# Two chained cross-attentions on 8 cores: row statistics of the layer-0 output on ScalarE, and new orders of work

**Profile.** The page is one execution under the profiler, slowest core; times in us unless marked ns, Lnnn a source line. Parts: engine busy times, 40 slices in busy tenths (PEclk is TensorE's granted clock), DMA queues, the critical chain, the costliest instruction groups (busy, mean ns, idle before and its releaser), DMA issues.

```text
span 68.3 us, 1402 instructions; the slowest of 8 cores (67.6 to 68.3 us)
## 1 busy us (share of the span) xinstructions
PE 62.3 (91%) x434; PEld 58.1 (85%) x434; DVE 53.5 (78%) x191; ACT 38.5 (56%) x124; POOL 26.4 (39%) x44
## 2 busy tenths in 40 slices
PE   4999397999999999999999999999999999999900
PEld 4999295899899998989999999999999899999700
DVE  0084269999859999999999796999999985688830
ACT  0713029597999799989793186006032596892200
POOL 5204040564474599992269596105540000000000
PEclk9999999999999999999999999999999999999998
DMA  0968999999999850000000000000000000000763
GB/s 1 260 104 183 304 303 290 342 294 284 294 302 305 266 230 29 0 0 0 10 0 0 0 0 0 0 0 0 0 0 0 14 0 0 0 0 0 270 233 111
DMA packets 3990, 7.56 MB, mean 111 GB/s; under 512 B 400, under 2 KB 1680, under 8 KB 3984
## 3 DMA queue, kind: packets, MB, share of 16 engines
q1 hardware_dynamic: 3552, 6.70, 31.9%
q10 hardware_dynamic: 432, 0.79, 4.8%
HBM read 6.44 MB, written 1.05 MB: 110 GB/s over the span
## 4 chain that ended last, share of the span: by engine, by line
PE 70%; DVE 12%; DMA 10%; issue 1%; POOL 1%; SPq 1%; DVEq 0%
PE bank L622 22%; DMA X<-in_all 10%; PE bank L615 6%; PE bank L617 6%; PE bank L616 6%; PE bank L721 4%; PE bank L752 4%; PE bank L765 4%; PE bank L822 3%; PE bank L793 3%; PE bank L805 3%; PE bank L816 3%; DVE X L1198 2%; PE bank L758 2%; DVE prob L1110 2%; DVE nmax L1128 2%
## 5 line engine op out<-in xcount | busy, mean ns | idle before, releaser
L622 PE MATMUL bank<-xT,A 128*128 128x256 f32 x32 | 7.8, 382 | 0.0
L393 ACT ACTIVATE xT<-bank 128x512 f32<-128x512 f32 x7 | 4.2, 604 | 6.2 <-PE bank L793 6.2
L622 PEld LDWEIGHTS bank<-xT,A 128*128 128x128 f32 x32 | 5.8, 190 | 0.8
L303 POOL TENSOR_TENSOR rstd<-wide_var,nhalf 128x4 f32<-128x4 f32 x4 | 4.1, 1031 | 5.5 <-DVE wide_var L1033 5.5
L299 POOL TENSOR_TENSOR rstd<-wide_var,nhalf 128x2 f32<-128x2 f32 x4 | 2.9, 719 | 7.9 <-DVE wide_var L1017 7.9
L503 ACT ACTIVATE prob<-bank,nmax 128x128 f32<-128x128 f32 x16 | 5.6, 367 | 0.5 <-DVE nmax L1128 0.4
L629 PE MATMUL bank<-zeros 128*128 128x128 f32 x22 | 4.7, 395 | 1.0 <-POOL zeros L279 1.0
L615 PE MATMUL bank<-Fhi,hi 128*128 128x258 f32 x16 | 5.3, 333 | 0.0
L629 PEld LDWEIGHTS bank<-zeros 128*128 128x128 f32 x22 | 4.5, 305 | 1.0 <-POOL zeros L279 1.0
L393 ACT ACTIVATE probT<-bank 128x256 f32<-128x256 f32 (+1 forms) x7 | 3.2, 479 | 3.6 <-PE bank L758 2.9
L307 POOL TENSOR_TENSOR orstd<-out_var,nhalf 128x2 f32<-128x2 f32 x4 | 2.8, 705 | 5.9 <-DVE out_var L1157 5.9
(11 more groups left out here) (149 smaller groups left out, 194.0 us busy)
## 6 DMA issues: line engine op xcount, KB each, us to landing
YV<-in_all SPq DMA_DIRECT2D x4, 256.0 KB, 9.8
X<-in_all SPq DMA_DIRECT2D x3, 256.0 KB, 9.6
value_w<-in_all SPq DMA_DIRECT2D x2, 384.0 KB, 10.8
out<-X SPq DMA_DIRECT2D x3, 256.0 KB, 2.5
row<-in_all SPq DMA_DIRECT2D x1, 640.0 KB, 14.0
WqT<-in_all ACTq DMA_DIRECT2D x2, 257.0 KB, 7.7
turned<-in_all SPq DMA_DIRECT2D x1, 512.0 KB, 14.6
Y1T<-in_all SPq DMA_DIRECT2D x1, 512.0 KB, 15.2
```

What stands on the lines that cost most here:

```text
L303: pool.tensor_tensor(rstd[g][:, PER:STATS], wide_var[g][:, PER:STATS], nhalf[:], ALU.pow).then_inc(yv_rooted, 1)
L393: act.activation(dst, src, ACT.Copy, scale=scale).then_inc(s, 1)
L622: last = pe.matmul(dst, lhsT, rhs, start=(k == 0), stop=(k == len(terms) - 1))
```

**Starting point.**

| what | value |
|---|---|
| median of 3 runs | 70.31 us (70.11 to 70.41) |
| the profiled execution | 70.43 us, span of its slowest core 68.3 us |
| spans of the 8 cores | 67.6 to 68.3 us |
| TensorE busy | 62.3 us, 91% of the span |
| VectorE busy | 53.5 us, 78% |
| ScalarE busy | 38.5 us, 56% |
| GpSimd busy | 26.4 us, 39% |
| share of TensorE in the chain that ended last | 70%, VectorE 12%, DMA 10% |
| TensorE's idle time by releaser | 1.1 us for WqT, 1.0 for the zeros, 0.5 for xn |
| row statistics of O on VectorE | 8 of 415 ns, 3.0 us; 8 aggregates, 1.0 us; 4 epsilon additions, 0.7 us |
| granted TensorE clock | 1.000 or 0.997 on every core |

**Task.**

```python
def _cma(x1, x2, ...):                       # twice: x2 = ctx_512 (a), x2 = fside (v)
    x1n = _ln(x1, ln1_g, ln1_b)
    x2n = _ln(x2, ln2_g, ln2_b)
    q, k, v = x1n @ Wq + bq, x2n @ Wk + bk, x2n @ Wv + bv
    attn = softmax(einsum('bqe,bke->bqk', q, k) * e ** -0.5)
    return einsum('bqk,bke->bqe', attn, v) @ Wo + bo

output = out_a + out_v + text                # layer 0; text is x [64,128,256]
residual = output
output = _ln(output, ln_g, ln_b) @ fc_W + fc_b
x = output + residual
# layer 1: keys and values from ctx_512 [64,128,128]
Q, K, V = x @ Wq + bq, key @ Wk + bk, key @ Wv + bv
weights = softmax(einsum('bqh,bkh->bqk', Q, K) * scale)
return x + einsum('bqk,bkh->bqh', weights, V) @ Wo + bo
```

**Change tried.** The variance of O's rows is taken on ScalarE in two passes: `sum_out` sums the row (scaled to minus the mean over 16), `square_out` sums the squares of the difference. GpSimd adds epsilon ahead of the root. Beside that, `copy_M`, `make_C(0)` and the copies of yvT go to ScalarE; fside's normalisation, `copy_values(1)`, `copy_W1`, `low_W(0)`, copies of x1T(0), x1T(1) and of prob1T(1..3) go to VectorE; the bias step of each group changes between VectorE and GpSimd; three of the eight `key_bias` steps go to ScalarE. Nearly all banks and all four orders are new. The loads and stores are as they were.

```diff
+            def sum_out(g):
+                act.wait_ge(o_added, g + 1)
+                for b in range(PER):
+                    last = act.activation(summed[:, b, :], O[g][:, b, :], ACT.Copy, scale=-DQ ** -1.5,
+                                          accum_out=out_mean[g][:, b:b + 1])
+                last.then_inc(out_averaged, 1)
+
+            def square_out(g):
+                act.wait_ge(out_averaged, g + 1)
+                if g > 0:
+                    act.wait_ge(out_squared, g)
+                for b in range(PER):
+                    last = act.activation(squares[:, b, :], O[g][:, b, :], ACT.Square, scale=DQ ** -0.5,
+                                          bias=out_mean[g][:, b:b + 1], accum_out=out_spread[g][:, b:b + 1])
+                last.then_inc(out_squared, 1)
...
             def root_out(g):
-                pool.wait_ge(out_widened, 2 * g + 2)
+                pool.wait_ge(out_squared, g + 1)
+                pool.tensor_tensor(out_var[g][:], out_spread[g][:], eps[:], ALU.add).then_inc(out_widened, 1)
+                pool.wait_ge(out_widened, g + 1)
                 pool.tensor_tensor(orstd[g][:], out_var[g][:], nhalf[:, 0:PER], ALU.pow).then_inc(out_scaled, 1)
```

The end of ScalarE's list:

```diff
             exps(3)
-            high_ctx(1)
-            copy_W1()
+            sum_out(0)
+            square_out(0)
+            sum_out(1)
             copy_biases()
-            high_F()
             copy_probT(3)
             high_o(0)
-            high_ctx(2)
-            high_o(1)
+            high_F()
             high_ctx(3)
-            copy_x1T(0)
-            high_o(2)
-            copy_t1(0)
-            copy_x1T(1)
+            high_o(1)
+            key_bias(0, 0)
+            key_bias(0, 1)
+            square_out(1)
+            sum_out(2)
+            square_out(2)
+            sum_out(3)
+            high_o(3)
+            square_out(3)
+            key_bias(3, 0)
+            copy_x1T(2)
             copy_t1(1)
             exps1(0, 0)
...
```

TensorE's list, at its start, its middle and its end:

```diff
             warm_clock(8, bank[7][:, 0:128])
             keys(0)
             turn_b1()
-            warm_clock(3, bank[7][:, 0:128])
+            warm_clock(4, bank[7][:, 0:128])
+            turn_x(0)
             multiply_A(0)
-            turn_x(0)
             keys(1)
             turn_A(0)
             turn_x(1)
             multiply_A(1)
+            multiply_M()
+            turn_A(1)
             queries(0, 0)
-            turn_A(1)
-            multiply_M()
...
+            project(0)
+            project(1)
+            turn_o(0)
+            context(2)
+            pe.wait_ge(exp_done, 4)
             turn_biases()
-            project(0)
-            turn_probs(2)
+            turn_probs(3)
             layer1_offsets()
-            project(1)
-            turn_probs(3)
-            pe.wait_ge(W1_ready, 1)
-            turn_o(0)
-            pe.wait_ge(bias_ready, 1)
-            context(2)
             turn_o(1)
             context(3)
+            project(2)
             fc(0, 0)
             fc(0, 1)
-            project(2)
+            turn_o(2)
             project(3)
...
             project1(1, 0)
             project1(1, 1)
+            project1(2, 0)
             context1(3)
-            project1(2, 0)
             project1(2, 1)
             project1(3, 0)
             project1(3, 1)
```

The end of VectorE's list:

```diff
+            copy_prob1T(2)
+            invert_sums1(1)
+            finish(0, 0)
             invert_sums1(2)
-            finish(0, 0)
-            copy_ctx1(2)
             finish(0, 1)
+            copy_prob1T(3)
+            invert_sums1(3)
             finish(1, 0)
             finish(1, 1)
-            invert_sums1(3)
             finish(2, 0)
             finish(2, 1)
             finish(3, 0)
             finish(3, 1)
```

More of the change, by code:

```diff
@@ L42 @@
 BO, LNG_ROW, LNB_ROW, BV1_ROW, NROW = 0, 2, 3, 4, 5
-B1_BANK, M_BANK, W1_BANK, C1_BANK, WR_BANK, MEAN_BANK, BIAS_BANK = 1, 4, 2, 7, 4, 6, 3
-K_BANK = (0, 4)
-A_BANK = (2, 7)
+B1_BANK, M_BANK, W1_BANK, C1_BANK, WR_BANK, MEAN_BANK, BIAS_BANK = 0, 1, 4, 5, 2, 5, 3
+K_BANK = (1, 4)
+A_BANK = (3, 7)
 AT_BANK = (5, 2)
[L49 to L65, removed]
+V_BANK = (5, 3)
+W_BANK = (6, 0)
+XT_BANK = (2, 6, 1, 2)
+YVT_BANK = (7, 0, 1, 3)
+T_BANK = (3, 4, 5, 7)
+S_BANK = (2, 7, 5, 3)
+PT_BANK = (1, 2, 7, 0)
+CT_BANK = (6, 1, 7, 4)
+PROJ_BANK = (0, 6, 3, 1)
+OT_BANK = (1, 6, 7, 0)
+X1T_BANK = (4, 4, 3, 1)
+T1_BANK = (6, 6, 4, 2)
+P1T_BANK = (7, 1, 7, 4)
+C1T_BANK = (4, 2, 1, 2)
+FC_BANK = ((0, 2), (5, 3), (2, 1), (7, 5))
+S1_BANK = ((0, 2), (3, 5), (6, 0), (3, 5))
+PROJ1_BANK = ((6, 0), (3, 7), (5, 6), (0, 1))
+R1_SCALAR = ((0, 0), (0, 1), (3, 0))
+R1_VECTOR = ((1, 0), (1, 1), (2, 0), (2, 1), (3, 1))
 def build(nc, x, yv, y1T, rows, wk, wqT, values_w, layer1_keys_w, layer1_values_w, fc_w, turned_w, out):
@@ L167, in build @@
         A_turned = sem("A_turned")
-        A_ready = [sem(f"A_ready{a}") for a in range(2)]
+        A_ready = sem("A_ready")
         c_ready = sem("c_ready")
@@ L194, in build @@
         ctx_normed = [sem(f"ctx_normed{g}") for g in range(NG)]
-        fside_normed = [sem(f"fside_normed{g}") for g in range(NG)]
+        fside_normed = sem("fside_normed")
         xT_ready, xT_copied = sem("xT_ready"), [sem(f"xT_copied{g}") for g in range(NG)]
-        yvT_ready, yvT_copied = sem("yvT_ready"), [sem(f"yvT_copied{g}") for g in range(NG)]
+        yvT_ready, yvT_copied = sem("yvT_ready"), sem("yvT_copied")
         t_ready, tT_copied = sem("t_ready"), [sem(f"tT_copied{g}") for g in range(NG)]
@@ L209, in build @@
         fc_ready, x1_added = sem("fc_ready"), sem("x1_added")
-        r1_parted = sem("r1_parted")
-        x1T_ready, x1T_copied = sem("x1T_ready"), sem("x1T_copied")
+        r1_parted, r1_scaled = sem("r1_parted"), sem("r1_scaled")
+        x1T_ready, x1T_copied = sem("x1T_ready"), [sem(f"x1T_copied{g}") for g in range(NG)]
         t1_ready, t1T_copied = sem("t1_ready"), [sem(f"t1T_copied{g}") for g in range(NG)]
@@ L214, in build @@
         exp1_done, sum1_inverted = sem("exp1_done"), sem("sum1_inverted")
-        prob1T_ready, prob1T_copied = sem("prob1T_ready"), sem("prob1T_copied")
-        ctx1T_ready, c1T_copied = sem("ctx1T_ready"), [sem(f"c1T_copied{g}") for g in range(NG)]
+        prob1T_ready, prob1T_copied = sem("prob1T_ready"), [sem(f"prob1T_copied{g}") for g in range(NG)]
+        ctx1T_ready, c1T_copied = sem("ctx1T_ready"), sem("c1T_copied")
         proj1_ready, final_added = sem("proj1_ready"), sem("final_added")
@@ L368, in _ @@
             root_yv(2)
+            root_x(3)
             shift_yv(2)
-            root_x(3)
             root_yv(3)
+            scale_fc()
             shift_yv(3)
-            scale_fc()
             sum_bo()
+            mul_b0()
+            mul_bf()
             mul_mean()
-            mul_bf()
-            mul_b0()
-            low_W(0)
             norm_probs(2)
             norm_probs(3)
+            root_out(0)
             low_F()
-            root_out(0)
-            bias_o(0)
             bias_o(1)
@@ L398, in warm_exp, with make_C @@
                 act.activation(warm[:], zeros[:, 0:2], ACT.Exp)
+            def make_C(a):
+                act.wait_ge(Wk_loaded[0], 16)
+                act.wait_ge(idents_made, 1)
+                act.activation(C[a][:], center[:], ACT.Identity, bias=col[:, B2 + a:B2 + a + 1],
+                               scale=col[:, G2 + a:G2 + a + 1]).then_inc(C_made[a], 1)
             def scale_A(a):
@@ L404, in scale_A @@
                                           scale=col[:, G1 + 2 * a + d:G1 + 2 * a + d + 1])
-                last.then_inc(A_ready[a], 1)
+                last.then_inc(A_ready, 1)
             def copy_keys(a):
@@ L431, in high_W, with product_M, copy_M @@
                     copy(Whi[:, a, :], bank[W_BANK[a]][:, 0:256], Whi_made[a])
-            def copy_W1():
-                act.wait_ge(W1_multiplied, 1)
-                copy(W1f[:], bank[W1_BANK][:, 0:256], W1_ready)
+            def product_M():
+                return bank[M_BANK][:, 0:CQ * (DK + 1)].rearrange("p (d k) -> p d k", d=CQ)
+            def copy_M():
+                act.wait_ge(M_multiplied, 1)
+                copy(Mf[:], product_M(), M_copied, SCALE)
             def copy_biases():
@@ L463, in acc_bf @@
                 add_up(2, sums[:, CQ:2 * CQ], bf_summed, 1.0)
[L465 to L472, removed]
             def norm_ctx(g):
@@ L488, in copy_yvT @@
                 act.wait_ge(yvT_ready, g + 1)
-                copy(yvT[g][:], bank[YVT_BANK[g]][:], yvT_copied[g])
+                copy(yvT[g][:], bank[YVT_BANK[g]][:], yvT_copied)
             def copy_t(g):
@@ L520, in copy_x1T @@
                 act.wait_ge(x1T_ready, PER * (g + 1))
-                copy(x1T[g][:], bank[X1T_BANK[g]][:], x1T_copied)
+                copy(x1T[g][:], bank[X1T_BANK[g]][:], x1T_copied[g])
             def copy_t1(g):
@@ L533, in exps1, with key_bias @@
                                scale=1.0, accum_out=rs1[g][:, b:b + 1]).then_inc(exp1_done, 1)
```

(165 more changed lines are left out.)

115 lines of the change are left out of this document (50 added, 65 removed).

**Estimate beforehand.** TensorE was taken to set the end. From 70.31 us, 0.2 for small holes and 0.3 for the earlier last rows were subtracted, giving 69.8 us, range 69.1 to 70.8.

**After the run.** The edit cost 4.1% of the run time.

| | kernel before | changed kernel |
|---|---|---|
| median | 70.14 us (69.94 to 70.41, 6 runs) | 73.59 us (72.44 to 74.07, 6 runs) |
| ratio, 95% interval | 1 | 1.0409 (1.0339 to 1.0479) |
| profiled execution, span of its slowest core | 70.43 us, 68.3 us | 74.07 us, 72.2 us |
| busy in it: TensorE, VectorE, ScalarE, GpSimd | 62.3, 53.5, 38.5, 26.4 us | 64.7, 55.7, 42.3, 25.5 us |
| spans of the cores in it | 67.6 to 68.3 us | 67.7, 68.3, **72.2**, 68.2, 68.1, **69.9**, 68.0, 68.1 us |

The account below looks back on a forecast made before the run.

Parts of the forecast that it names:

- TensorE sets the end from about 11 us on: From group 1's normalised x at 11.08 us, nearly the whole chain of waits was taken as TensorE work; no product removed.
- The chain through the normalised probabilities at 27.95 us hides only a few tenths of idle time: Stretch of other engines before TensorE resumes at 29.40 us: TensorE had other work meanwhile, so only tenths were idle.
- Turning x of group 0 earlier is worth nothing: At the start: it fills a hole before 8.32 us, but dense work still begins at 11.08 us; gain zero.
- The statistics fit into ScalarE, 16 passes of 0.40 us, 6.4 us: Row statistics leave VectorE; ScalarE, busy 1 to 2 us in every 4, takes the passes, their latency beside hi/lo products.
- VectorE's relief closes small holes of TensorE, 0.2 us: VectorE, freed of statistics, spends most of it on copies of x1 and probabilities; perhaps 0.2 us gained.
- VectorE starts its last four rows 0.3 us earlier: At the end, group 2's first product moves ahead of the last context product; about 0.3 us gained.
- The strongest way to a slower kernel was a late probability copy on ScalarE, a hole of 1.0 us: Group 3's probability copy behind three ScalarE sums opens a TensorE hole, time 70.8 us; slower of any kind had 0.24.

**Why the prediction was wrong.**

The main cause: the new orders set three GpSimd products of two SBUF matrices (the weighting of weight matrices by rows), 1.24 us each, over VectorE's normalisation of yv of the last group. Two VectorE instructions that take 0.60 us together then took 2.52 us, and TensorE stood for 2.3 to 2.8 us on the two cores caught in the profiled execution, with a lowered clock behind it on one, which cost 1.6 us more. With GpSimd held back until those instructions and the next one were done the kernel took 70.97 us, 0.9985 of the kernel before (0.9883 to 1.0087), where the changed kernel beside it took 73.84 us, 1.0306 of it (1.0252 to 1.036). The same collision put into the kernel before by moving two steps raised that one from 72.94 to 75.16 us.

- *TensorE sets the end from about 11 us on.* Right, and it is why the hole costs so much: with TensorE full behind it, little of it comes back. Core 5, with a hole of 2.8 us and its clock at 1.00, took 2.7 us longer than the slowest core of the kernel before from the turning of group 1's x to the start of its last row of products (10.23 to 64.96 against 11.08 to 63.07 us).
- *The chain through the normalised probabilities at 27.95 us hides only a few tenths of idle time.* This is the step that failed, by what it left out. For the kernel before the tenths are right: TensorE's weight load waited 0.3 us there. But nothing was added for what the new orders do to the same stretch, and its 1.40 us for that one step were taken as work. The step took 0.69 us for group 0, beside no more than a GpSimd power of four columns, and 0.68 us on the changed kernel's slowest core once GpSimd's products were done. So the row showed a VectorE instruction waiting for GpSimd, and with it what any reordering of the two lists had to be examined for. The diff moves GpSimd's scaling of the fc weights ahead of the last shift and puts the fside of group 3 on VectorE; both were in it, and neither was priced. In its place the runs showed a hole of 2.3 to 2.8 us.
- *Turning x of group 0 earlier is worth nothing.* Not refuted: the turning of group 1's x, which opens the dense part, came at 9.66 to 11.31 us on the eight cores (median 10.24), against 10.26 to 11.08 (median 10.67) before. The kernel before with only two later steps moved had 9.66 to 10.74 (median 10.33), so a difference of 0.4 us lies within what the loads do.
- *The statistics fit into ScalarE, 16 passes of 0.40 us, 6.4 us.* Right in kind: no wait of TensorE for them showed. In size a little low: from start to start a sum took 0.40 to 0.42 us and a square 0.49 to 0.51 us, some 7.3 us for the sixteen. With the statistics back on VectorE and all else as changed the kernel took 77.61 us, with VectorE nearly full from 36 to 52 us and TensorE not; where they stand in VectorE's list has a part in that.
- *VectorE's relief closes small holes of TensorE, 0.2 us.* Of the wrong sign. On core 1, not caught, TensorE took 54.7 us from the turning of group 1's x to the end of its last products (10.42 to 63.30 + 1.83), against 53.9 us on the slowest core of the kernel before (11.08 to 63.07 + 1.89); it is 54.6 to 55.0 us on the six cores not caught and 53.9 to 54.4 us on the eight of before. Of these 0.8 us, 0.5 are a wait for tT of group 3, behind VectorE's probabilities (1.64 us instead of 0.68) and a cast (1.36 us for 256 columns, 0.29 where GpSimd was idle): the same collision in its lesser form.
- *VectorE starts its last four rows 0.3 us earlier.* Not found: VectorE ended 0.6 us behind the last product in both kernels. In the changed one its last steps wait again for the products (0.39 and 0.31 us). A possible reason is that the first product of group 2, moved ahead of the last context's product, no longer covers the copy of that context; this was not tried.
- *The strongest way to a slower kernel was a late probability copy on ScalarE, a hole of 1.0 us.* No such hole appeared. The forecast took the eight cores as one, too: in the profiled execution six of eight end where they did before, and the slowest of the eight does not.

What the Trainium skill says bears on the main cause: "SBUF — State Buffer", in its section "SBUF: two separate sides", has VectorE and GpSimd share a pair of ports under an exclusive lock that is held for the whole instruction by whichever starts first, and lets only VectorE instructions in a 2-port mode or with two SBUF inputs meet it. The traces of the weighting agree: 1.30 us instead of 0.34 us for one normalisation beside a product of 1.24 us, and 0.91 us for two when the product was cut in four; and VectorE's steps that read PSUM (nmax at 0.69 us, the copy of xT at 0.69 us, on core 1 with GpSimd's weighting or its sum running) kept their time. It goes both ways: on core 0, where the weighting began at 24.87 us, when the last normalisation already ran, the normalisations kept 0.59 us for two and it was the first product that took 2.01 us instead of 1.26. But the traces do not agree for all instructions: in the kernel before a GpSimd power with two SBUF inputs of four columns ran from 22.95 to 24.05 us, and VectorE's product of two SBUF inputs, begun at 23.62 us, took its 0.69 us. By the measurements it is the wide GpSimd products that have to be kept away.

Two things stay open. Why the clock falls behind a hole on one core and not on the next was not found. That the fall to 0.50 follows from the hole is what the rows suggest (on the slowest core, 1.00 before it, 0.50 from 30 to 32 us, 1.00 again from 34 us on), but core 5 had a hole of 2.8 us and kept its clock; and with the collision put into the kernel before, of four cores that waited 2.1 or 2.2 us two fell to 0.50 (70.9 and 71.1 us) and two did not (68.9 and 69.7 us). And what the statistics' move is worth in the orders of before was not tried.

**What to carry to other kernels.**

Where a VectorE instruction lasts longer than its like, look at what GpSimd does at that time before taking the duration as work. Before reordering lists, mark the wide GpSimd instructions with two SBUF inputs and the VectorE instructions from SBUF to SBUF that lie on the path, and keep them apart by a semaphore, or cut the GpSimd ones small. A race that is decided by when a load lands will be lost somewhere: in the twelve executions of the changed kernel the slowest of the eight cores took 70.6 to 73.4 us, where the fastest of the eight took 67.7 to 68.7. Read all cores, since the metric is the slowest of them.

**What the runs showed of the hardware.**

- A row of VectorE instructions pays once for each: after each GpSimd product one VectorE instruction got through, and then the next product went first. Two normalisations took 2.52 us beside products of 1.24 us.
- GpSimd did not lose by it: its three products took 3.71 us while VectorE stood, and 4.19 us on a core where VectorE's other steps ran between. Where VectorE was first, GpSimd stood: 2.01 us for one product.
- Width counts: the same VectorE step (128x512, two SBUF inputs) took 1.40 us beside GpSimd's 128x512 products and 0.69 us beside a GpSimd power of 128x4 that lasted 1.10 us.
- Data that land early can make a kernel slower. On core 5 the rows were there at once and the weighting began at 24.38 us, over the normalisations; on core 1 GpSimd waited 1.29 us for them, and the core ended 1.6 us earlier.
- A hole of 2.35 us in TensorE's work was followed by a stretch at 1.2 GHz on one core, a hole of 2.76 us on another was not.
